# Middle and scan stages of a two-part model block: orders written out, every silu by tanh, casts and outer products moved between engines

## The chip, the cores and the metric

The kernel runs on the 8 cores of one Trainium2 chip. Each core holds 2 of the 16 batches and works alone. The metric is the device time of the slowest core in microseconds.

## The reference

The first part is a graph attention layer with four iterations. The second, which the change touches, is a causal convolution, a norm and a clipped linear scan:

```python
xc = silu(conv(x @ W_in.T + t_emb)); xn = layernorm(xc)
Bm, Cm, dt = split(xn @ W_xproj.T)
Ad = 1 + 0.01 * tanh(dt @ W_dt.T + b_dt) * A
h = clip(h * Ad[:, None] + Bd[:, None] * xt[None, :], -10, 10)
y = (ct . h) + D * xn
out = x + y * silu(gate) @ W_out.T
```

There are 128 steps, 16 states and 256 channels to each of the two batches.

## The kernel before

Five engine programs, each an order written out by hand, wait for each other by semaphores. Behind the eight attention slots comes the middle stage of a batch b: `convolve(b)` on TensorE, a silu (for batch 0 by tanh on ScalarE with `silu_product`, for batch 1 by Silu in `convolved`), the norm, `project`, then `step_size`, `decay`, `inverse_decay`, and `products`, a running product of inverse decays (`inv`). `first_part`, `left_over`, `second_part` and `all_parts` split it into three bf16 parts (`Y3`), which carry the clip bounds. `input_weights` makes `BT`, and `running_sums` makes `TRI`, the triangle scaled by a capped norm.

The scan stage goes over 16 units u of four groups of channels; 0 to 7 belong to batch 0. For a unit, `outer` writes E (the outer product of `XN` and `BT`) on VectorE, GpSimd or ScalarE; TensorE's `upper(u)` sums it over time with four float32 products with `TRI` and adds the upper bound; ScalarE's `upper(u)` copies that to `HI`; `lower(u)` on TensorE adds the lower bound; `scan(u)` on VectorE (line 989) clips with running max and min into one of `NV` buffers V; `weighted(u)` on GpSimd (line 279) multiplies by `CR`; `collect(u)` on TensorE sums over states. `first_states` makes the first column of a batch, for which `UCUT` is a clip. The dictionary `side` puts the small works of batch 1 between the units. Line 300 is the helper of all matmuls, 680, 683 and 677 those of VectorE's tensor_scalar, scalar_tensor_tensor and tensor_tensor, and 1071 that of ScalarE.

Of the kernel before, what the change touches and what calls it, by code (L numbers as in the profile page):

```python
# [17 lines left out]
ALU = mybir.AluOpType  # L18
# [29 lines left out]
XS_GAIN = (2, 1)  # L48
MAGIC = 1597463007.0
ROOT_STEPS = 3  # L50
NV = 4
WARM = (8, 3, 2, 2, 2, 8)
ACT_UNITS = 11
# [32 lines left out]
def build_program(nc, xT, adj, w128, mask, rows, ind, bits, small, w16, out):  # L86
    with ExitStack() as ctx:
# [90 lines left out]
        TH = sb("TH", [P, DI])  # L178
# [33 lines left out]
        def row(name, a=0, b=None):  # L212
# [15 lines left out]
            conv_product conv_tanh gate_product xs_ready gate_ready stats_ready moments_ready centred  # L228
# [69 lines left out]
        def _(pe):  # L298
# [223 lines left out]
            def upper(u):  # L522

                k = u % NBANKS
                if u >= NBANKS:
                    pe.wait_ge(s["v_ready"], u - NBANKS + 1)
                elif u < B:
                    pe.wait_ge(s["gate_ready"], u + 1)
# [4 lines left out]
                for g in range(GU):  # L533
                    if u == 0 and g == 0:
                        pe.wait_ge(s["e_pool_ready"], 1)
                    elif u == 0 and g == GU // 2:
                        wait_e(pe, u)
                    mm(bank[k][:, g * S:(g + 1) * S], E[:, u, g * P:(g + 1) * P], TRI[:, u // UPB, :], g == 0, False)
# [14 lines left out]
            def collect(u):  # L553
# [61 lines left out]
            def project_out(b, c):  # L615
# [3 lines left out]
                if c == OC - 1:  # L619
# [28 lines left out]
            first_inputs_everywhere(0)  # L648
            project(1)
            turn_products(0)  # L650
            stay_warm(WARM[5], 3)
            first_factors(0)

            side = {0: lambda: rows_of_bc(0), 1: lambda: (weights_everywhere(0), linear_part(0)),
                    4: lambda: (skip_part(0), add_linear(0), first_inputs(1), turn_decay(1)),
                    5: lambda: (first_inputs_everywhere(1), turn_products(1)), 6: lambda: first_factors(1),
                    7: lambda: rows_of_bc(1), 8: lambda: (weights_everywhere(1), linear_part(1)), 10: lambda: (skip_part(1), add_linear(1))}
            for u in range(UNITS):
# [5 lines left out]
                if u >= 4:  # L664
                    collect(u - 4)
            lower(UNITS - 1)
            for c in range(OC):
                project_out(0, c)
            for u in range(UNITS - 4, UNITS):
                collect(u)  # L670
            for c in range(OC):
                project_out(B - 1, c)

        @block.vector
        def _(v):
# [236 lines left out]
            def first_states(b):  # L912
# [4 lines left out]
                ts(UCUT[:, b, :], UNEG[:, b, :], bank[6 + b][:, 194:195], bank[6 + b][:, 193:194], ALU.max, ALU.min).then_inc(s["ucut_ready"], 1)  # L917
# [39 lines left out]
            ahead = list(E_ORDER["dve"])  # L957

            def next_outer():
                if ahead:  # L960
                    u = ahead.pop(0)
                    if u == UPB:
                        v.wait_ge(s["bt_ready"], B)
                        v.wait_ge(s["xn_ready"], B)
                    outer(nc.vector, u).then_inc(s["e_dve_ready"], 1)
# [6 lines left out]
            def gate(b, c):  # L972
# [3 lines left out]
                tt(Z[:, b, c * S:(c + 1) * S], y, GATE[:, b, c * S:(c + 1) * S], ALU.mult).then_inc(s["z_ready"], 1)  # L976
# [5 lines left out]
            def scan(u):  # L982
# [6 lines left out]
                nc.vector.tensor_tensor_scan(V[:, u % NV, :], bank[u % NBANKS], HI[:, u, :], 0.0, ALU.max, ALU.min).then_inc(s["v_ready"], 1)  # L989
# [13 lines left out]
            normed(0)  # L1003
            step_times_a(0)
# [4 lines left out]
            first_part(0)  # L1009
            left_over(0)  # L1010
            input_weights(0)
            running_sums(0)
            second_part(0)
            growth(0)
            all_parts(0)
            output_weights(0)
            first_states(0)
            next_outer()
            spread(1)
            next_outer()  # L1020
            moments(1)
            variance(1)
            scan(0)
            centre(1)
            projections(1)
            scan(1)
            causal(0)
# [4 lines left out]
            scan(2)  # L1032
            own_group(1)
            products(1)
            scan(3)
            first_part(1)
            left_over(1)
            second_part(1)
            growth(1)
            input_weights(1)  # L1040
            output_weights(1)
# [27 lines left out]
        def _(act):  # L1069
# [99 lines left out]
            def upper(u):  # L1169
                act.wait_ge(s["hi_product"], u + 1)  # L1170
                a_(HI[:, u, :].rearrange("p (g t) -> p g t", t=S)[:, :, 1:],
                   bank[u % NBANKS].rearrange("p (g t) -> p g t", t=S)[:, :, 1:], ACT.Copy).then_inc(s["hi_ready"], 1)

            def outer_state(b, n):

                o = E[:, ACT_UNITS:UNITS, :].rearrange("p u (g n c) -> p (u g) n c", n=NST, c=CG)[:, :, n, :]
                return a_(o, XN[:, b, (ACT_UNITS - b * UPB) * GU * CG:].rearrange("p (g c) -> p g c", c=CG), ACT.Copy, scale=BT[:, b, n:n + 1])

            def first_rows(b):
# [3 lines left out]
                   ACT.Copy, scale=CLIP).then_inc(s["first_rows_ready"], 1)  # L1183
                act.wait_ge(s["bt_ready"], b + 1)
# [3 lines left out]
            first_rows(0)  # L1188
            side = {0: lambda: keep_rows(0), 1: lambda: keep_weights(0), 2: lambda: step_size(1), 3: lambda: squares(1), 5: lambda: first_rows(1),
                    7: lambda: keep_rows(1), 8: lambda: keep_weights(1)}  # L1190
            for u in range(UNITS):
# [3 lines left out]
                if 6 <= u < 10:
                    if u == 6:
                        act.wait_ge(s["bt_ready"], B)
                    for n in range((u - 6) * NST // 4, (u - 5) * NST // 4):
                        outer_state(1, n).then_inc(s["e_act_ready"], 1)

        @block.gpsimd
        def _(pool):
# [46 lines left out]
            pool.wait_ge(s["bt_ready"], 1)  # L1249
            pool.wait_ge(s["xn_ready"], 1)  # L1250
# [119 lines left out]
```

## Time and profile before

| | |
|---|---|
| median of 3 runs | 114.59 us (114.5 to 114.78) |
| profiled execution | 114.21 us |
| its span on the slowest core | 112.4 us |
| PE, DVE, ACT, POOL busy | 98.0, 71.9, 36.3, 36.4 us |

The 1.81 us between span and time lie around the program. PE's busy time takes in pipelined matmuls and 25 idle ones that keep the clock, so it does not say that TensorE is at its peak.

### The profile page before, as it was taken

The numbers are of one execution on the slowest core, as the hardware profiler recorded it, in microseconds if no ns is written. First come the engines' busy times: TensorE is split into PE (matmuls) and PEld (weight loads), VectorE is DVE, ScalarE is ACT, GpSimd is POOL, SyncE is SP. The second block draws the span as 40 slices with busy tenths as digits, with TensorE's granted clock in tenths as the row PEclk, the third lists the DMA queues.
The fourth block names the chain that finished last, engine by engine and source line by source line (L and its number), as shares of the span: only waits on it lengthen the run. The fifth ranks groups of instructions, "written<-read, shape, count | busy, mean of one in ns | idle before, by whom it ended". The sixth has DMA issues, their size and how long they took to land.

```text
span 112.4 us, 1975 instructions; the slowest of 8 cores (109.7 to 112.4 us)
## 1 busy us (share of the span) xinstructions
PE 98.0 (87%) x733; PEld 72.5 (65%) x733; DVE 71.9 (64%) x190; ACT 36.3 (32%) x104; POOL 36.4 (32%) x54
## 2 busy tenths in 40 slices
PE   6996999799999999999989979934959994999961
PEld 2543897678878879786867648823736672675631
DVE  5402431768769778765637788989097996176781
ACT  5030001233433332422674035600252984123200
POOL 2000101000192000000204924299942786247640
PEclk9999999999999999999999999998599999999998
DMA  3799950000000000000000000000000000000001
GB/s 42 147 258 290 296 208 13 0 6 3 0 0 0 6 3 0 0 0 6 0 0 0 0 0 0 6 3 0 0 0 0 0 9 0 0 0 0 0 6 47
DMA packets 1948, 3.79 MB, mean 34 GB/s; under 512 B 241, under 2 KB 1154, under 8 KB 1938
## 3 DMA queue, kind: packets, MB, share of 16 engines
q1 hardware_dynamic: 1440, 3.21, 10.6%
q10 hardware_dynamic: 498, 0.44, 1.2%
q8 instruction: 6, 0.10, 0.3%
q14 instruction: 4, 0.03, 0.1%
HBM read 3.52 MB, written 0.13 MB: 33 GB/s over the span
## 4 chain that ended last, share of the span: by engine, by line
PE 67%; DVE 11%; DMA 8%; issue 6%; POOL 3%; ACT 2%; ACTq 0%; DVEq 0%; POOLq 0%
PE banks L300 65%; DMA ADJ<-adj 8%; DVE V L989 2%; POOL E L274 2%; DVE ES L760 1%; DVE TRI L680 1%; POOL HI L279 1%; DVE UCUT L680 1%; PE banks L399 1%; DVE HI L279 1%; ACT L1071 1%; PE banks L493 1%; DVE NM L680 1%; DVE E L274 1%; ACT JUNK L1071 0%
## 5 line engine op out<-in xcount | busy, mean ns | idle before, releaser
L989 DVE TENSOR_TENSOR_SCAN V<-banks,HI 128x512 f32<-128x512 f32 x16 | 19.2, 1212 | 7.2 <-PE banks L300 7.2
L279 POOL TENSOR_TENSOR HI<-V,CR 128x512 f32<-128x512 f32 x15 | 19.7, 1323 | 11.2 <-DVE V L989 11.1
L300 PE MATMUL banks<-TRI,E 128*128 128x128 f32 x128 | 19.2, 295 | 0.2 <-DVE E L274 0.2
L300 PEld LDWEIGHTS banks<-TRI,E 128*128 128x128 f32 x128 | 16.5, 200 | 3.1 <-issue 2.7
L1071 ACT ACTIVATE HI<-banks 128x508 f32<-128x508 f32 x16 | 9.5, 594 | 26.4 <-PE banks L300 26.3
L300 PE MATMUL banks<-idle 128*128 128x512 bf16 x25 | 10.0, 547 | 1.0 <-DVE idle L685 1.0
L300 PE MATMUL banks<-HI,W 128*32 128x128 f32 x128 | 6.7, 286 | 4.4 <-POOL HI L279 4.3
L300 PE MATMUL banks<-Y,BITS 128*128 128x512 bf16 x32 | 10.2, 395 | 0.1
L760 DVE TENSOR_REDUCE ES<-banks 128x128 f32<-128x512 f32 x8 | 5.5, 691 | 6.0 <-PE banks L300 6.0
L300 PE MATMUL banks<-XC,W 128*128 128x128 f32 x44 | 9.3, 294 | 0.0
L1237 POOL TENSOR_TENSOR root<-root_of,consts 128x1 f32<-128x1 f32 x2 | 1.1, 563 | 23.2 <-DVE root_of L680 23.2
L300 PEld LDWEIGHTS banks<-HI,W 128*32 128x32 f32 x128 | 2.6, 108 | 8.3 <-POOL HI L279 4.7
L300 PEld LDWEIGHTS banks<-XC,W 128*128 128x128 f32 x44 | 6.9, 198 | 0.1
L274 POOL TENSOR_TENSOR E<-XN,BT 128x512 f32<-128x512 f32 (+1 forms) x7 | 6.5, 942 | 1.6 <-DVE BT L677 1.6
L1071 ACT ACTIVATE PT<-banks 128x128 f32<-128x128 f32 x8 | 2.2, 278 | 12.1 <-PE banks L399 12.1
L300 PEld LDWEIGHTS banks<-idle 128*128 128x128 bf16 x25 | 3.0, 135 | 4.6 <-issue 2.9
L1071 ACT ACTIVATE E<-XN,BT 128x160 f32<-128x160 f32 x16 | 5.5, 416 | 0.0
L300 PE MATMUL banks<-XT,W 128*128 128x128 f32 (+1 forms) x22 | 5.1, 314 | 0.0
L683 DVE SCALAR_TENSOR_TENSOR PP<-banks,W,PL 128x128 f32<-128x128 f32 x8 | 2.8, 350 | 3.0 <-PE banks L300 2.9
L1071 ACT ACTIVATE VT<-banks,pvb,pv 128x128 f32<-128x128 f32 x8 | 3.6, 453 | 3.1 <-PE banks L300 3.1
L1071 ACT ACTIVATE EX<-EL,nmax 128x128 f32<-128x128 f32 x8 | 3.2, 402 | 3.5 <-DVE nmax L769 3.5
L1216 POOL TENSOR_SCALAR nA<-nA 128x16 f32<-128x16 f32 x1 | 0.3, 287 | 12.4 <-ACT nA L1071 12.4
(180 smaller groups left out, 190.5 us busy)
## 6 DMA issues: line engine op xcount, KB each, us to landing
ROWS<-rows SPq DMA_DIRECT2D x1, 912.0 KB, 11.4
W<-w SPq DMA_DIRECT2D x2, 384.0 KB, 7.1
W<-w SPq DMA_DIRECT2D x1, 512.0 KB, 11.3
W<-w SPq DMA_DIRECT2D x1, 320.0 KB, 10.1
W<-w SPq DMA_DIRECT2D x1, 288.0 KB, 9.8
XT<-xT ACTq DMA_DIRECT2D x1, 128.0 KB, 6.2
ADJ<-adj ACTq DMA_DIRECT2D x1, 128.0 KB, 8.5
W<-w SPq DMA_DIRECT2D x1, 128.0 KB, 9.1
```

What stands on the lines that cost most here:

```text
L274: return e.tensor_tensor(E[:, u, first * P:(first + groups) * P].rearrange("p (g n c) -> p g n c", n=NST, c=CG), x4, b4, ALU.mult)
L279: return e.tensor_tensor(HI[:, u, :].rearrange("p (g t) -> p g t", g=GU), V[:, u % NV, :].rearrange("p (g t) -> p g t", g=GU), CR[:, u // ...
L300: return nc.tensor.matmul(o, a, b, start=start, stop=stop, **k)
L399: nc.tensor.transpose(bank[U_BANK[n % B]][:, TP], PR[:, n, :], ident).then_inc(s["p_turned"], 1)
L493: x = nc.tensor.transpose(bank[4 + b][:, c * S:(c + 1) * S], XS[:, b, c * P:(c + 1) * P], ident)
L680: return nc.vector.tensor_scalar(o, a, s1, s2, op0) if op1 is None else nc.vector.tensor_scalar(o, a, s1, s2, op0, op1)
L683: return nc.vector.scalar_tensor_tensor(out=o, in0=a, scalar=sc, in1=b, op0=op0, op1=op1)
L760: nc.vector.tensor_reduce(ES[:, n, :], banks[:, 0:TYPES, cols(n % B)].rearrange("p k j -> p j k"), AX.X, ALU.max).then_inc(s["es_ready"], 1)
L989: nc.vector.tensor_tensor_scan(V[:, u % NV, :], bank[u % NBANKS], HI[:, u, :], 0.0, ALU.max, ALU.min).then_inc(s["v_ready"], 1)
L1071: return nc.scalar.activation(o, i, f, bias=bias, scale=scale, **k)
L1216: ts(nA[:, 1, :], nA[:, 0, :], -0.01, None, ALU.mult).then_inc(s["na_ready"], 1)
L1237: tt(root[:, 0, b:b + 1], root_of[:, 0, b:b + 1], consts[:, 3:4], ALU.pow).then_inc(s["norm_root"], 1)
```

## The change

Every silu is now a tanh on ScalarE and one product on VectorE (`silu_product`, `silu_gate`; the gate's factor 0.5 goes into `gate`'s product, and `XS_GAIN` is 2 for both batches). `TRI` and the casts p1 and p2 are made by ScalarE. `UCUT` is a scalar_tensor_tensor with one bound broadcast from PSUM. E of units 0 and 8 to 10 is made on VectorE, 1 to 4 and 11 on GpSimd, the rest on ScalarE in two runs. `collect` stands in fours, V has six buffers, and the orders are written out anew.

```diff
-XS_GAIN = (2, 1)
+XS_GAIN = (2, 2)
 MAGIC = 1597463007.0
 ROOT_STEPS = 3
-NV = 4
+NV = 6
 WARM = (8, 3, 2, 2, 2, 8)
-ACT_UNITS = 11
+ACT_RUNS = ((5, 8), (12, 16))
 NBANKS = 4
...
-            if u >= ACT_UNITS:
+            if any(lo <= u < hi for lo, hi in ACT_RUNS):
                 return "act"
-            return "dve" if u in (1, 2, 8, 9, 10) else "pool"
+            return "dve" if u in (0, 8, 9, 10) else "pool"
...
-            condition(1)
             turn(last)
             kept_context(last)
+            condition(1)
+            context(last)
             turn_convolved(0)
-            context(last)
             gate(0)
             project(0)
             convolve(1)
+            turn_decay(0)
+            first_inputs(0)
+            gate(1)
+            first_inputs_everywhere(0)
+            turn_products(0)
+            stay_warm(WARM[5], 2)
             turn_convolved(1)
-            gate(1)
-            first_inputs(0)
-            turn_decay(0)
-            first_inputs_everywhere(0)
             project(1)
-            turn_products(0)
-            stay_warm(WARM[5], 3)
-            first_factors(0)
-
-            side = {0: lambda: rows_of_bc(0), 1: lambda: (weights_everywhere(0), linear_part(0)),
-                    4: lambda: (skip_part(0), add_linear(0), first_inputs(1), turn_decay(1)),
-                    5: lambda: (first_inputs_everywhere(1), turn_products(1)), 6: lambda: first_factors(1),
-                    7: lambda: rows_of_bc(1), 8: lambda: (weights_everywhere(1), linear_part(1)), 10: lambda: (skip_part(1), add_linear(1))}
+
+            side = {0: lambda: first_factors(0), 1: lambda: (rows_of_bc(0), first_inputs(1)),
+                    2: lambda: (weights_everywhere(0), linear_part(0), turn_decay(1), first_inputs_everywhere(1)), 3: lambda: turn_products(1),
+                    4: lambda: (skip_part(0), add_linear(0)), 5: lambda: first_factors(1), 6: lambda: rows_of_bc(1),
+                    7: lambda: (weights_everywhere(1), linear_part(1), collects(0, 4)), 9: lambda: (skip_part(1), add_linear(1)),
+                    11: lambda: collects(4, 8), 13: lambda: [project_out(0, c) for c in range(OC)], 15: lambda: collects(8, 12)}
             for u in range(UNITS):
                 upper(u)
                 if u >= 1:
                     lower(u - 1)
                 if u in side:
                     side[u]()
-                if u >= 4:
-                    collect(u - 4)
             lower(UNITS - 1)
-            for c in range(OC):
-                project_out(0, c)
-            for u in range(UNITS - 4, UNITS):
-                collect(u)
-            for c in range(OC):
-                project_out(B - 1, c)
+            collects(12, UNITS - 1)
+            project_out(B - 1, 0)
+            collect(UNITS - 1)
+            project_out(B - 1, 1)
 
         @block.vector
...
+            def running_sums(b):
+
+                act.wait_ge(s["cap_root"], b + 1)
+                act.wait_ge(s["w6_loaded"], 16)
+                a_(TRI[:, b, :], w("tri"), ACT.Copy, scale=root[:, 1, b:b + 1]).then_inc(s["tri_ready"], 1)
+
+            def first_part(b):
+
+                act.wait_ge(s["inv_ready"], b + 1)
+                a_(p1[:, b, :], inv[:, b, :], ACT.Copy).then_inc(s["p1_ready"], 1)
+
+            def second_part(b):
+                act.wait_ge(s["rest_ready"], b + 1)
+                a_(p2[:, b, :], rest[:, b, :], ACT.Copy).then_inc(s["p2_ready"], 1)
...
+            outer_pool(1)
+            outer_pool(2)
+            norm_root(1)
+            outer_pool(3)
+            outer_pool(4)
             for c in range(OC):
                 reorder(0, c)
             skip(0)
-            side = {3: lambda: reorder(1, 0), 4: lambda: reorder(1, 1), 5: lambda: skip(1)}
-            ahead = E_ORDER["pool"][1:]
-            for u in ahead[:1]:
-                outer(nc.gpsimd, u).then_inc(s["e_pool_ready"], 1)
-            norm_root(1)
-            for u in ahead[1:2]:
-                outer(nc.gpsimd, u).then_inc(s["e_pool_ready"], 1)
+            weigh(0)
             cap_root(1)
-            for u in ahead[2:]:
-                outer(nc.gpsimd, u).then_inc(s["e_pool_ready"], 1)
-            for u in range(UNITS - 1):
-                if u in side:
-                    side[u]()
-                pool.wait_ge(s["cr_ready"], u // UPB + 1)
-                pool.wait_ge(s["v_ready"], u + 1)
-                weighted(nc.gpsimd, u).then_inc(s["q_ready"], 1)
+            weigh(1)
+            weigh(2)
+            weigh(3)
+            outer_pool(11)
+            weigh(4)
+            reorder(1, 0)
+            weigh(5)
+            reorder(1, 1)
+            weigh(6)
+            skip(1)
+            for u in range(7, UNITS - 1):
+                weigh(u)
 
```

On TensorE, behind the first-column factors of batch 0 (`FIRST`), there stood before (Y3 is the bounds, BCR the turned rows of BT and CT):

```order
L598 MATMUL banks<-IDENT,BT 16x128 [waits start_ready,ct_ready]
L599 MATMUL banks<-IDENT,CT 16x128
L300 MATMUL banks<-TRI,E 128x128 [waits e_dve_ready,gate_ready]
L300 MATMUL banks<-TRI,E 128x128 x3
L300 MATMUL banks<-Y3,BITS 128x512
L300 MATMUL banks<-Y3,BITS 128x512 [waits hi_ready]
L300 MATMUL banks<-BCR,SMALL 128x128 [waits bc_kept]
L300 MATMUL banks<-BCR 128x128 [waits at_ready]
L300 MATMUL banks<-TRI,E 128x128 [waits e_dve_ready]
L300 MATMUL banks<-TRI,E 128x128 x3
L300 MATMUL banks<-Y3,BITS 128x512
L300 MATMUL banks<-Y3,BITS 128x512 [waits hi_ready]
```

Now, at the same place:

```order
L304 MATMUL banks<-Y3,BITS 128x512
L304 MATMUL banks<-Y3,BITS 128x512 [waits hi_ready]
L608 MATMUL banks<-IDENT,BT 16x128 [waits start_ready,ct_ready]
L609 MATMUL banks<-IDENT,CT 16x128
L304 MATMUL banks<-consts,XN 128x1 [waits xn_ready]
L304 MATMUL banks<-consts,XN 128x1
L304 MATMUL banks<-TRI,E 128x128 [waits e_pool_ready,gate_ready]
L304 MATMUL banks<-TRI,E 128x128 x3
L304 MATMUL banks<-Y3,BITS 128x512
L304 MATMUL banks<-Y3,BITS 128x512 [waits hi_ready]
```

The product with XN, which waits for the norm of batch 1, has moved from behind unit 4 to ahead of unit 2.

On VectorE, from the first scan (V) on, before:

```order
L989 SCALAR_TENSOR_TENSOR V<-banks,HI 128x512 [waits start_ready,lo_product]
L683 SCALAR_TENSOR_TENSOR CEN<-XS,mv,ROWS 128x256
L683 SCALAR_TENSOR_TENSOR PRJ<-banks,root,PB 128x48 [waits affine_ready,proj_product,norm_root]
L989 SCALAR_TENSOR_TENSOR V<-banks,HI 128x512 [waits lo_product]
L677 TENSOR_TENSOR MT<-banks,TRI 128x128 [waits tri_ready,mt_product]
L683 SCALAR_TENSOR_TENSOR XN<-CEN,root,ROWS 128x256 [waits centred,norm_root]
L677 TENSOR_TENSOR tha<-th,nA 128x16 [waits na_ready,th_ready]
L680 TENSOR_SCALAR adec<-tha 128x16 [waits tha_ready]
L890 RECIPROCAL ia3<-adec 128x48 [waits a_ready]
L989 SCALAR_TENSOR_TENSOR V<-banks,HI 128x512 [waits lo_product]
L677 TENSOR_TENSOR XSEL<-GMASK,banks 128x32 [waits gmask_ready,xfirst_product]
L897 SCALAR_TENSOR_TENSOR inv<-banks,zero 48x128 [waits zeroed,ia_turned]
L989 SCALAR_TENSOR_TENSOR V<-banks,HI 128x512 [waits lo_product]
```

and now:

```order
L986 SCALAR_TENSOR_TENSOR V<-banks,HI 128x512 [waits start_ready,lo_product]
L689 SCALAR_TENSOR_TENSOR XN<-CEN,root,ROWS 128x256 [waits centred,norm_root]
L683 TENSOR_TENSOR tha<-th,nA 128x16 [waits na_ready,th_ready]
L686 TENSOR_SCALAR adec<-tha 128x16 [waits tha_ready]
L901 RECIPROCAL ia3<-adec 128x48 [waits a_ready]
L986 SCALAR_TENSOR_TENSOR V<-banks,HI 128x512 [waits lo_product]
L683 TENSOR_TENSOR XSEL<-GMASK,banks 128x32 [waits gmask_ready,xfirst_product]
L908 SCALAR_TENSOR_TENSOR inv<-banks,zero 48x128 [waits zeroed,ia_turned]
L683 TENSOR_TENSOR MT<-banks,TRI 128x128 [waits tri_ready,mt_product]
L689 SCALAR_TENSOR_TENSOR rest<-p1,W,inv 48x128 [waits p1_ready]
L986 SCALAR_TENSOR_TENSOR V<-banks,HI 128x512 [waits lo_product]
```

The second scan stands behind the norm and decay of batch 1, and the left-over part (`rest`), which waits for p1, stands ahead of the third.

On GpSimd, behind the skip product (XD), the last outer products and the first weighted units before:

```order
L1232 TENSOR_TENSOR XD<-XQ,ROWS 128x256 [waits xq_ready]
L274 TENSOR_TENSOR E<-XN,BT 128x512
L1237 TENSOR_TENSOR root<-root_of,consts 128x1 [waits variance_ready]
L274 TENSOR_TENSOR E<-XN,BT 128x512
L1242 TENSOR_SCALAR root_of<-ssq 128x1 [waits squares_summed]
L1244 TENSOR_TENSOR root<-root_of,consts 128x1 [waits square_capped]
L274 TENSOR_TENSOR E<-XN,BT 128x512 x3
L279 TENSOR_TENSOR HI<-V,CR 128x512 [waits v_ready,cr_ready] x3
```

and now:

```order
L1270 TENSOR_TENSOR XD<-XQ,ROWS 128x256 [waits xq_ready]
L283 TENSOR_TENSOR HI<-V,CR 128x512 [waits v_ready,cr_ready]
L1280 TENSOR_SCALAR root_of<-ssq 128x1 [waits squares_summed]
L1282 TENSOR_TENSOR root<-root_of,consts 128x1 [waits square_capped]
L283 TENSOR_TENSOR HI<-V,CR 128x512 [waits v_ready,cr_ready] x3
L278 TENSOR_TENSOR E<-XN,BT 128x512 [waits xn_ready,bt_ready]
L283 TENSOR_TENSOR HI<-V,CR 128x512 [waits v_ready,cr_ready]
L1264 COPY XQ<-XN 128x4x4x8 [waits xn_ready]
```

Three outer products in a row ahead of the first weighted unit are gone; one stands between the fourth and the fifth.

## Rows read from the trace of the kernel before

**Rows 1.** One-microsecond slices while and after TensorE stood: busy by engine, granted clock.

```profile
76.00:77.00 1.00, 0.00 (x0) 0.00 (x0) 0.96 (x2) 0.00 (x0) 1.00 (x2) 1.00 0.00 0
...
78.00:79.00 1.00, 1.00 (x5) 1.00 (x6) 0.75 (x1) 0.00 (x0) 1.00 (x2) 0.50 0.00 0
```

**Rows 2.** Timeline, TensorE standing, and what stood beside it.

```profile
73.06 3.12 POOL L274 TENSOR_TENSOR E<-XN,BT 128x512 f32<-128x512 f32 x3
...
76.14 3.77 POOL L279 TENSOR_TENSOR HI<-V,CR 128x512 f32<-128x512 f32 x3
76.29 1.25 DVE L683 SCALAR_TENSOR_TENSOR rest<-p,W,inv 48x128 f32<-48x128 bf16 x1
...
77.45 0.50 PE L300 MATMUL banks<-HI,W 128*32 128x128 f32 x8 [3.41 <-POOL HI L279]
...
83.04 1.29 POOL L279 TENSOR_TENSOR HI<-V,CR 128x512 f32<-128x512 f32 x1 [1.45 <-DVE V L989]
83.06 1.36 DVE L680 TENSOR_SCALAR TRI<-W,root 128x128 f32<-128x128 f32 x1
...
95.03 0.68 PE L300 MATMUL banks<-IDENT,XD 128*128 128x128 f32 x4 [1.54 <-issue]
```

**Rows 3.** Timeline, middle stage.

```profile
55.49 1.28 ACT L1071 ACT_TABLE_LOAD   x1
...
58.28 0.21 ACT L1071 ACTIVATE th<-PRJ 128x16 f32<-128x16 f32 x1
...
61.10 1.90 PE L300 MATMUL banks<-idle 128*128 128x512 bf16 x8
61.20 0.17 DVE L677 TENSOR_TENSOR BT<-PRJ,banks 128x16 f32<-128x16 f32 x1
...
63.46 1.16 PE L300 MATMUL banks<-TRI,E 128*128 128x128 f32 x8
```

**Rows 4.** Timeline, first units of the scan stage.

```profile
66.04 1.13 PE L300 MATMUL banks<-TRI,E 128*128 128x128 f32 x8 [0.20 <-DVE E L274]
...
67.00 0.59 PE L300 MATMUL banks<-Y,BITS 128*128 128x512 bf16 x2
...
67.64 1.22 DVE L989 TENSOR_TENSOR_SCAN V<-banks,HI 128x512 f32<-128x512 f32 x1 [0.54 <-PE banks L300]
...
69.59 1.05 PE L300 MATMUL banks<-TRI,E 128*128 128x128 f32 x8
69.79 1.22 DVE L989 TENSOR_TENSOR_SCAN V<-banks,HI 128x512 f32<-128x512 f32 x1 [0.38 <-PE banks L300]
...
70.91 1.05 PE L300 MATMUL banks<-TRI,E 128*128 128x128 f32 x8
...
71.11 0.48 DVE L683 SCALAR_TENSOR_TENSOR XN<-CEN,root,ROWS 128x256 f32<-128x256 f32 x1
...
72.28 1.16 DVE L989 TENSOR_TENSOR_SCAN V<-banks,HI 128x512 f32<-128x512 f32 x1
...
73.22 0.60 PE L300 MATMUL banks<-consts,XN 1*128 1x1 f32 x4
```

**Rows 5.** Timeline, a VectorE outer product and the GpSimd ones beside it, ScalarE's parts.

```profile
83.45 1.37 ACT L1071 ACTIVATE E<-XN,BT 128x160 f32<-128x160 f32 x4
...
86.52 2.33 DVE L989 TENSOR_TENSOR_SCAN V<-banks,HI 128x512 f32<-128x512 f32 x2
...
87.88 4.67 POOL L279 TENSOR_TENSOR HI<-V,CR 128x512 f32<-128x512 f32 x3 [2.86 <-DVE V L989]
...
88.77 0.93 DVE L274 TENSOR_TENSOR E<-XN,BT 128x512 f32<-128x512 f32 x1
```

**Rows 6.** Timeline, the second half.

```profile
98.32 1.16 PE L300 MATMUL banks<-TRI,E 128*128 128x128 f32 x8
...
100.20 1.16 PE L300 MATMUL banks<-TRI,E 128*128 128x128 f32 x8
...
105.58 2.34 DVE L989 TENSOR_TENSOR_SCAN V<-banks,HI 128x512 f32<-128x512 f32 x2 [0.65 <-PE banks L300]
```

More of the change, by code:

```diff
@@ L534, in upper @@
                     if u == 0 and g == 0:
-                        pe.wait_ge(s["e_pool_ready"], 1)
+                        pe.wait_ge(s["e_dve_ready"], 1)
                     elif u == 0 and g == GU // 2:
                         wait_e(pe, u)
-                    mm(bank[k][:, g * S:(g + 1) * S], E[:, u, g * P:(g + 1) * P], TRI[:, u // UPB, :], g == 0, False)
+                    mm(scan_bank(u)[:, g * S:(g + 1) * S], E[:, u, g * P:(g + 1) * P], TRI[:, u // UPB, :], g == 0, False)
                 if u == 0:
@@ L564, in collect, with collects @@
                     x.then_inc(s["y_product"], 1)
+            def collects(a, b):
+                for u in range(a, b):
+                    collect(u)
             def skip_part(b):
@@ L916, in first_states @@
                 v.wait_ge(s["uneg_ready"], b + 1)
-                ts(UCUT[:, b, :], UNEG[:, b, :], bank[6 + b][:, 194:195], bank[6 + b][:, 193:194], ALU.max, ALU.min).then_inc(s["ucut_ready"], 1)
+                stt(UCUT[:, b, :], UNEG[:, b, :], bank[6 + b][:, 194:195], bank[6 + b][:, 193:194].broadcast_to((P, NGRP)), ALU.max, ALU.min
+                    ).then_inc(s["ucut_ready"], 1)
                 v.wait_ge(s["ucut_ready"], b + 1)
@@ L955, in output_weights, with outer_dve @@
                 tt(CT[:, b, :], PRJ[:, b, NST:2 * NST], at[:, b, :], ALU.mult).then_inc(s["ct_ready"], 1)
[L957 to L964, printed above, removed]
+            def outer_dve(u):
+                v.wait_ge(s["bt_ready"], u // UPB + 1)
+                v.wait_ge(s["xn_ready"], u // UPB + 1)
+                if u == 0:
+                    for first in (0, GU // 2):
+                        outer(nc.vector, 0, first, GU // 2).then_inc(s["e_dve_ready"], 1)
+                else:
                     outer(nc.vector, u).then_inc(s["e_dve_ready"], 1)
@@ L1008, in _ @@
             products(0)
-            first_part(0)
+            silu_product(1)
+            input_weights(0)
+            outer_dve(0)
             left_over(0)
-            input_weights(0)
-            running_sums(0)
-            second_part(0)
+            spread(1)
+            all_parts(0)
+            moments(1)
+            variance(1)
             growth(0)
-            all_parts(0)
             output_weights(0)
             first_states(0)
[L1018 to L1023, printed above, removed]
+            silu_gate(1)
             centre(1)
             projections(1)
-            scan(1)
-            causal(0)
+            scan(0)
             normed(1)
@@ L1031, in _ @@
             inverse_decay(1)
-            scan(2)
+            scan(1)
             own_group(1)
             products(1)
-            scan(3)
[L1036 to L1041, printed above, removed]
+            causal(0)
+            left_over(1)
+            scan(2)
+            input_weights(1)
+            growth(1)
+            output_weights(1)
+            scan(3)
+            all_parts(1)
+            outer_dve(8)
             scan(4)
-            all_parts(1)
-            running_sums(1)
+            outer_dve(9)
+            scan(5)
             first_states(1)
-            next_outer()
-            scan(5)
             scan(6)
-            next_outer()
+            outer_dve(10)
             scan(7)
-            next_outer()
+            causal(1)
             scan(8)
@@ L1062, in _ @@
             weighted(nc.vector, UNITS - 1).then_inc(s["q_last_ready"], 1)
+            result(0)
             gate(B - 1, 0)
             gate(B - 1, 1)
-            result(0)
             result(B - 1)
@@ L1125, in _, with conv_tanh @@
             exponentials(SLOTS - 1)
-            act.wait_ge(s["conv_product"], 1)
-            a_(TH[:], bank[CONV_BANK[0]][:, 0:DI], ACT.Tanh, scale=0.5).then_inc(s["conv_tanh"], 1)
-            def convolved(b):
+            def conv_tanh(b):
                 act.wait_ge(s["conv_product"], b + 1)
-                a_(XS[:, b, :], bank[CONV_BANK[b]][:, 0:DI], ACT.Silu).then_inc(s["xs_ready"], 1)
+                a_(TH[:, b, :], bank[CONV_BANK[b]][:, 0:DI], ACT.Tanh, scale=0.5).then_inc(s["conv_tanh"], 1)
             def turned(b):
@@ L1136, in turned, with gate_tanh @@
                 a_(XST[:, b, :], bank[4 + b][:, 0:OC * S], ACT.Copy).then_inc(s["xst_ready"], 1)
-            def gates(b):
+            def gate_tanh(b):
                 act.wait_ge(s["gate_product"], b + 1)
-                a_(GATE[:, b, :], bank[b][:, 0:OC * S], ACT.Silu).then_inc(s["gate_ready"], 1)
+                a_(GATE[:, b, :], bank[b][:, 0:OC * S], ACT.Tanh, scale=0.5).then_inc(s["gate_tanh"], 1)
             def step_size(b):
@@ L1171, in upper, with outer_states, first_decays @@
                 a_(HI[:, u, :].rearrange("p (g t) -> p g t", t=S)[:, :, 1:],
[L1172 to L1179, printed above, removed]
+                   scan_bank(u).rearrange("p (g t) -> p g t", t=S)[:, :, 1:], ACT.Copy).then_inc(s["hi_ready"], 1)
+            def outer_states(b, first, count):
+                act.wait_ge(s["bt_ready"], b + 1)
+                lo, hi = ACT_RUNS[b]
+                for n in range(first, first + count):
+                    o = E[:, lo:hi, :].rearrange("p u (g n c) -> p (u g) n c", n=NST, c=CG)[:, :, n, :]
+                    x = XN[:, b, (lo - b * UPB) * GU * CG:(hi - b * UPB) * GU * CG].rearrange("p (g c) -> p g c", c=CG)
+                    a_(o, x, ACT.Copy, scale=BT[:, b, n:n + 1]).then_inc(s["e_act_ready"], 1)
+            def first_decays(b):
                 act.wait_ge(s["ia_ready"], b + 1)
@@ L1183, in first_rows, with first_inputs @@
                    ACT.Copy, scale=CLIP).then_inc(s["first_rows_ready"], 1)
+            def first_inputs(b):
                 act.wait_ge(s["bt_ready"], b + 1)
@@ L1186, in first_rows @@
                    ACT.Copy).then_inc(s["first_rows_ready"], 1)
[L1188 to L1191, printed above, removed]
-                upper(u)
-                if u in side:
-                    side[u]()
[L1195 to L1199, printed above, removed]
+            conv_tanh(0)
+            keep_turned(SLOTS - 1)
+            turned(0)
+            gate_tanh(0)
+            step_size(0)
+            squares(0)
+            conv_tanh(1)
+            first_decays(0)
+            running_sums(0)
+            first_part(0)
+            gate_tanh(1)
+            first_inputs(0)
+            second_part(0)
+            turned(1)
+            outer_states(0, 0, 2)
+            upper(0)
+            step_size(1)
+            outer_states(0, 2, 2)
+            upper(1)
+            keep_rows(0)
+            squares(1)
+            keep_weights(0)
+            outer_states(0, 4, 3)
+            upper(2)
+            first_decays(1)
+            outer_states(0, 7, 3)
+            upper(3)
+            first_part(1)
+            outer_states(0, 10, 3)
+            upper(4)
+            second_part(1)
+            outer_states(0, 13, 3)
+            running_sums(1)
+            first_inputs(1)
+            upper(5)
+            outer_states(1, 0, 2)
+            upper(6)
+            keep_rows(1)
+            outer_states(1, 2, 2)
+            upper(7)
+            keep_weights(1)
+            outer_states(1, 4, 3)
+            upper(8)
+            outer_states(1, 7, 3)
+            upper(9)
+            outer_states(1, 10, 3)
+            upper(10)
+            outer_states(1, 13, 3)
+            for u in range(11, UNITS):
+                upper(u)
         @block.gpsimd
@@ L1248, in _, with outer_pool, weigh @@
             cap_root(0)
-            pool.wait_ge(s["bt_ready"], 1)
-            pool.wait_ge(s["xn_ready"], 1)
-            for first in (0, GU // 2):
-                outer(nc.gpsimd, 0, first, GU // 2).then_inc(s["e_pool_ready"], 1)
+            def outer_pool(u):
+                pool.wait_ge(s["bt_ready"], u // UPB + 1)
+                pool.wait_ge(s["xn_ready"], u // UPB + 1)
+                outer(nc.gpsimd, u).then_inc(s["e_pool_ready"], 1)
+            def weigh(u):
+                pool.wait_ge(s["cr_ready"], u // UPB + 1)
+                pool.wait_ge(s["v_ready"], u + 1)
+                weighted(nc.gpsimd, u).then_inc(s["q_ready"], 1)
+            outer_pool(1)
[3 more added lines that the diff above has]
+            outer_pool(4)
             for c in range(OC):
```

55 lines of the change are left out of this document (20 added, 35 removed).

## Prediction

> **What bounds the kernel now.** The chain that ended last lies mostly on TensorE, but its busy share is no peak, so I read the stage where the change works from the timeline, scan by scan. The scans are one to a unit; s0 starts at 67.64, s1 at 69.79, s2 at 72.28 [rows 4]. The row of two at 86.52 holds s5 and s6, so s6 starts at half of its 2.33 later, 87.69 [rows 5]; the row of two at 105.58 holds s14 and s15, so s15 starts at 106.75 [rows 6]. From s0 to s6 six units take 20.05 us (3.3 each), from s6 to s15 nine take 19.06 (2.1 each). What is the floor of a unit? Without a collect, two outer-product groups of TensorE start 1.32 apart, 69.59 and 70.91 [rows 4]; with one, 98.32 and 100.20, which is 1.88 [rows 6]. VectorE's scan is 1.22 and GpSimd's weighted product 1.26. So the end is TensorE's own pace, and the first six units are stalls.
>
> The stalls: TensorE stood 3.41 us at 77.45 for the first weighted product, which stood on GpSimd behind three outer products of 3.12 us [rows 2]. In the slice from 76 nothing ran on TensorE, and in the slice from 78 the granted clock is 0.50 (1.2 in place of 2.4 GHz) [rows 1]. A second stall goes with `TRI` of batch 1, 1.36 on VectorE at 83.06; a third ended at 95.03, 1.54 us that the row puts to issue, where the skip products wait for the causal product [rows 2].
>
> VectorE's operations in that stage are long where GpSimd runs. `rest` took 1.25 and ended at 77.54; GpSimd's weighted product that began at 76.14 ended at about 77.40, a third of 3.77 [rows 2]. `TRI` (1.36) began at 83.06 and ended at 84.42, GpSimd's at 84.33 [rows 2]. An outer product on VectorE took 0.93, and the three weighted products around it took 4.67 in place of 3.77 [rows 5, 2]: each holds the other up. `TRI` was issued 0.02 behind GpSimd's and lost; so the two take turns, one instruction each.
>
> **The change, part by part.** *Middle stage.* The table load of 1.28 at 55.49 goes, and tanh of the step size, at 58.28 behind it and behind the gate and the second silu [rows 3], may follow its input at about 56.6, since it now stands ahead of the second convolution's tanh. VectorE gets a gate product of about 0.40 ahead of the decay. The chain to `BT` then gives 60.05 where it stood at 61.20 [rows 3]: 1.15 earlier (bounds: 1.68 if the gate product slips into a gap, 0.5 if both batches' convolution holds the turned decay).
>
> That gain is not kept. Unit 0 on TensorE now stands behind `project(1)`, this behind ScalarE's copy of the turned XS, this behind p2, this behind `rest` on VectorE, and this behind both halves of E of unit 0. GpSimd starts E of unit 1 at the same signal. Taking turns with GpSimd's 1.04 (a third of 3.12 [rows 2]): first half to 60.55, GpSimd to 61.6, second half to 61.9, GpSimd to 62.9, `rest` to 63.05; p2 0.3, copy 0.4, project 0.45: unit 0 at 64.2, where it was 63.46 [rows 3]. If VectorE's two go through together, unit 0 comes at 63.05, when the idle matmuls (1.90 at 61.10 [rows 3], now from 59.9) and the projection let it. From unit 0 to s0 it was 4.18. Now unit 1 no longer waits for the first column, and s0 is set by VectorE: the first column, gate product (0.40), centring, projections; I take 3.85. So s0 at 68.05: **+0.4** (bounds -0.4 and +1.3).
>
> *s0 to s6.* The first stall goes: the three outer products are no longer ahead of the weighted products, and nothing collects before unit 7. In its place stand serial loops. s0 to s1: unit 2 waits for `first_inputs(1)`, this for XN of batch 1, this for s0. The scan 1.13, XN 0.48 [rows 4] and its signal, the inputs' products 0.53 of their 0.60 [rows 4], and from the start of a unit (66.04) to its scan (67.64) 1.60 [rows 4]: 3.85, where 2.15 stood. s1 to s2: `rest` waits for p1 on ScalarE, which stands behind the copy of unit 3, for which TensorE first waits for XSEL behind s1. XSEL is there at +1.35, unit 3 done with its upper bound at +2.9, copied at +3.6, cast at +3.95, `rest` at +4.25 where GpSimd is in the way a little: 4.25, where 2.49 stood. s2 to s3: scan 1.13, BT, at and CT 0.65: 1.85, or 2.65 where CT meets the weighted product of unit 2; before, 2.14. s3 to s4: scan, Y3 and E of unit 8: 2.1, or 3.2 where E waits for a turn. s4 to s5: scan and E of unit 9, 1.75. s5 to s6: TensorE waits for the first column of batch 1 ahead of the turned rows, and these stand ahead of unit 7: scan 1.13, three small operations 0.85, rows 0.3, unit 1.6: 3.95, or 4.9 where the last of the three meets GpSimd. The sum is 17.75 with no turn lost and 20.6 with all; I take the middle, 19.2, against 20.05: **-0.85**.
>
> At this place the Trainium skill speaks against the change: the page SBUF — State Buffer, section Who interferes with whom, says that a VectorE operation with two SBUF inputs contends with any GpSimd one that reads SBUF, and that the shared pair is an exclusive lock. `rest` and the outer product of VectorE have two such inputs, and the trace agrees (1.25 and 0.93). Moving the casts and TRI away would by that rule not free `rest`, Y3, CT or the outer products, and the sum by it is the 20.6.
>
> *ScalarE.* It takes four casts of 0.3, two TRI, and 32 outer-product parts instead of 16. Four of the old parts took 1.37 at 83.45 [rows 5], 0.34 each; 32 of at most that are 11 us in 50, in gaps of an engine that was 36.3 busy of 112.4. They are hidden, but the first 16 must be done ahead of unit 5: by the loops above at s2 + 2.1, when TensorE has stood 0.8 us, and s4 is later than what this allows. If that cover is gone it costs at most these 0.8. Bias copies and the `UCUT` form cost nothing seen: the latter is the same size, and it takes one SBUF input fewer than any that waited.
>
> *Clock.* The stand of 3.41 us was followed by a slice at 0.50 [rows 1]; a unit's 1.0 us of products then took 1.78. The new stand ahead of s6 is 2 to 4.8 us, while that of 1.54 ended at full clock. From none to 1.5 us; I take **+0.4**.
>
> *s6 to s15.* Collects in fours save the change of operands twice in a unit. A unit alone is 1.32, a collect about 0.36. Behind s6: bounds' products of batch 1 0.55, four collects 1.55, unit 8 1.6: 3.7; s8 1.45; s9 with the skip products 2.2; s10 1.4; s11 with four collects 3.0; s12 1.4; s13 with the output projection 1.8; s14 1.35; s15 behind four collects 1.9. The sum is 18.2 with the third stall (1.54) gone, against 19.06: **-0.85**. The bounds are -1.5 and 0. Six buffers matter only here: a scan waits for the weighted product of six units ago, so the collects late do not hold it. The end behind s15 keeps its chain (last weighted product, collect, gate, projection, result): 0.
>
> **The sum.** 0.4 - 0.85 + 0.4 - 0.85 = -0.9. The profiled execution took 114.21 (its span of 112.4 and 1.81 around it), 0.38 below the median of 114.59. 114.59 - 0.9 is 113.7.
>
> **The rivals.** (a) *Turns are rarely lost.* Were VectorE's operations mostly to find the shared way free, s0 would be 0.4 earlier than before, s0 to s6 17.75 (-2.3) and the clock stay up: -0.4 - 2.3 - 0.85 = -3.55, or 111.0. For it: GpSimd has fewer operations ahead of s3. Against: `rest` waited its full 1.25. (b) *Turns are lost throughout, slower.* The place is VectorE from s2 to s6 and the price 20.6 - 20.05 = +0.55, with +1.3 at s0, 1.5 for the clock that falls in the wait of 4.8 us ahead of s6, and -0.85: +2.5, or 117.1. One mechanism decides it, GpSimd's lock against VectorE; it turns the sign when it costs over 0.9 us more than I took, about one turn lost. By the skill's rule this is the case. (c) *The waits only change place:* the serial loops eat exactly what the stalls give: within 0.3%. (d) *The change doesn't do what it says:* the table load stays because Tanh has another set than Copy or Square. The row at 53 to 55 with tanh ahead of any load speaks against it; it would cost up to 1.28 in the middle stage, 115.0.
>
> **How the numbers follow.** My forecast 0.40, (a) 0.20, (b) 0.22, (c) 0.14, (d) 0.04. A measurement of this kernel tells about 0.3% (0.34 us) from no change. Faster takes in the forecast's greater part (0.36) and (a): 0.56. Same is (c) and 0.02 of the forecast: 0.16. Slower is (b), (d) and the 0.02 left: 0.28 with rounding. The range reaches from (a) at 111.0 to near (b): 110.8 to 116.6. The forecast's own is 112.5 to 114.6.
>
> **What would show it.** One table load, none at 55; BT at about 60; unit 0 at about 64; s0 at 68, s1 3.85 behind it; `rest` and E of units 0, 8, 9 longer than 0.34 and 0.68 where GpSimd is busy; TensorE standing ahead of unit 2 and ahead of the turned rows of batch 1, a clock below 1.00 behind the latter; 18.2 from s6 to s15. It is wrong if unit 0 starts by 63, or if s0 to s6 is below 18 or above 20.6.

## The result, and the profile after

The changed kernel takes 120.73 us (median of 4, 120.24 to 121.69) where the kernel before takes 114.69 (median of 4): a ratio of 1.051, with a 95% interval of 1.047 to 1.055, for which the 121.69 is left out, because one die of the chip was slower in it. The forecast was 113.7 with a range to 116.6; the time lies outside, on the other side of no change.

From the page of the changed kernel: its head, the granted clock (tenths), and the group that takes most of TensorE's time in the scan stage:

```profile
span 119.0 us, 1999 instructions; the slowest of 8 cores (115.7 to 119.0 us)
...
PEclk9985558999999999999995555559996569999997
...
L304 PE MATMUL banks<-TRI,E 128*128 128x128 f32 x128 | 22.8, 334 | 0.7 <-ACT E L1063 0.7
```

The group of outer products had 19.2 us and 295 ns of one before; now the same 128 take 22.8 and 334. Nothing in them changed but the clock: the row of the clock has two stretches of fives and sixes in its second half. (The stretch near its start lies in the first part, which the change leaves alone; cores of both kernels have one there, three before and five now, and the comparison below starts behind it.) The kernel before, in slices of five microseconds on core 2, had only a 0.77 and a 0.89 in the second half of its work. Slices of the changed kernel, in order PE, PEld, DVE, ACT and POOL busy, then the granted clock:

```profile
60.00:65.00 5.00, 3.44 (x20) 2.58 (x18) 2.48 (x8) 1.68 (x5) 3.78 (x5) 0.78 0.00 0
65.00:70.00 5.00, 3.73 (x15) 2.60 (x15) 3.42 (x10) 1.77 (x7) 1.09 (x3) 0.50 0.00 0
70.00:75.00 5.00, 5.00 (x19) 3.81 (x19) 1.79 (x4) 0.86 (x5) 0.14 (x1) 0.50 0.00 0
75.00:80.00 5.00, 5.00 (x20) 3.92 (x20) 1.76 (x6) 3.62 (x13) 3.12 (x4) 0.51 0.00 2
...
85.00:90.00 5.00, 1.66 (x14) 1.17 (x14) 4.10 (x6) 0.86 (x2) 4.34 (x5) 1.00 0.00 0
90.00:95.00 5.00, 5.00 (x45) 3.40 (x44) 1.81 (x2) 2.43 (x8) 1.85 (x2) 0.52 0.01 2
95.00:100.00 5.00, 4.78 (x30) 3.94 (x30) 2.60 (x4) 2.81 (x8) 1.63 (x2) 0.80 0.00 0
```

From 65 to 80 and from 90 to 95 TensorE is granted 0.50 to 0.52, that is 1.2 of 2.4 GHz, and from 70 on it is busy for all of these slices: it works at half speed, it doesn't wait. In 85 to 90 it stands for two thirds of the time. The middle stage, whose rows answer to [rows 3]:

```profile
50.38 0.16 DVE L779 RECIPROCAL rsum<-sums 128x1 f32<-128x1 f32 x1 [0.63 <-ACT EX L1063]
...
58.31 0.17 DVE L683 TENSOR_TENSOR BT<-PRJ,banks 128x16 f32<-128x16 f32 x1
...
58.52 1.63 DVE L278 TENSOR_TENSOR E<-XN,BT 128x256 f32<-128x256 f32 x2
58.56 2.51 POOL L278 TENSOR_TENSOR E<-XN,BT 128x512 f32<-128x512 f32 x2 [1.72 <-DVE BT L683]
...
60.07 1.15 DVE L689 SCALAR_TENSOR_TENSOR rest<-p,W,inv 48x128 f32<-48x128 bf16 x1
...
61.88 0.65 PE L304 MATMUL banks<-WXC,XST 128*128 128x48 f32 x4 [1.56 <-ACT XST L1063]
...
62.36 1.60 PE L304 MATMUL banks<-TRI,E 128*128 128x128 f32 x8
```

`BT` comes at 58.31, and unit 0 at 62.36. Each core starts its work at another time, so I count from the last reciprocal of the attention, at 50.38 here, and on core 2 of the kernel before, the core of [rows 3], at 52.24:

```profile
52.24 0.16 DVE L773 RECIPROCAL rsum<-sums 128x1 f32<-128x1 f32 x1 [0.63 <-ACT EX L1071]
```

`BT` stood at 8.96 behind it and stands at 7.93: 1.03 earlier. Unit 0 stood at 11.22 and stands at 11.98. The gain is eaten between the two rows on VectorE: E of unit 0 takes 1.63 in two halves, GpSimd's two products 2.51 instead of two thirds of 3.12 [rows 2], and `rest` 1.15; TensorE's projection waits 1.56 for ScalarE's copy (XST) that stands behind them.

The scans, whose starts answer to [rows 4], [rows 5] and [rows 6], on VectorE:

```profile
68.23 1.22 DVE L986 TENSOR_TENSOR_SCAN V<-banks,HI 128x512 f32<-128x512 f32 x1 [1.10 <-PE banks L304]
...
73.79 1.22 DVE L986 TENSOR_TENSOR_SCAN V<-banks,HI 128x512 f32<-128x512 f32 x1 [3.18 <-PE banks L304]
...
79.20 1.21 DVE L986 TENSOR_TENSOR_SCAN V<-banks,HI 128x512 f32<-128x512 f32 x1
...
81.77 1.21 DVE L986 TENSOR_TENSOR_SCAN V<-banks,HI 128x512 f32<-128x512 f32 x1
...
83.97 1.22 DVE L986 TENSOR_TENSOR_SCAN V<-banks,HI 128x512 f32<-128x512 f32 x1
...
86.45 1.21 DVE L986 TENSOR_TENSOR_SCAN V<-banks,HI 128x512 f32<-128x512 f32 x1
...
91.78 1.22 DVE L986 TENSOR_TENSOR_SCAN V<-banks,HI 128x512 f32<-128x512 f32 x1 [2.61 <-PE banks L304]
...
97.40 1.22 DVE L986 TENSOR_TENSOR_SCAN V<-banks,HI 128x512 f32<-128x512 f32 x1 [3.81 <-PE banks L304]
...
101.40 2.54 DVE L986 TENSOR_TENSOR_SCAN V<-banks,HI 128x512 f32<-128x512 f32 x2 [1.27 <-PE banks L304]
...
105.25 2.54 DVE L986 TENSOR_TENSOR_SCAN V<-banks,HI 128x512 f32<-128x512 f32 x2 [1.31 <-PE banks L304]
...
109.89 3.88 DVE L986 TENSOR_TENSOR_SCAN V<-banks,HI 128x512 f32<-128x512 f32 x3 [1.91 <-PE banks L304]
```

These rows are s0 to s7, s9 with s10, s11 with s12, and s13 to s15. So s15 starts at about 112.5 (3.88 less one of 1.24, behind 109.89). Laid beside core 6 of the kernel before, the same core, where the rows read

```profile
51.22 0.16 DVE L773 RECIPROCAL rsum<-sums 128x1 f32<-128x1 f32 x1 [0.63 <-ACT EX L1071]
...
67.37 1.22 DVE L989 TENSOR_TENSOR_SCAN V<-banks,HI 128x512 f32<-128x512 f32 x1 [0.54 <-PE banks L300]
...
86.27 2.33 DVE L989 TENSOR_TENSOR_SCAN V<-banks,HI 128x512 f32<-128x512 f32 x2
...
105.33 2.34 DVE L989 TENSOR_TENSOR_SCAN V<-banks,HI 128x512 f32<-128x512 f32 x2 [0.65 <-PE banks L300]
```

the legs are:

| leg | before | after | difference | forecast |
|---|---|---|---|---|
| last reciprocal to s0 | 16.15 | 17.85 | +1.70 | +0.4 |
| s0 to s6 | 20.07 | 23.55 | +3.5 | -0.45 with the clock |
| s6 to s15 | 19.06 | 20.8 | +1.7 | -0.85 |
| s15 to the last result (before, on core 2: [rows 6] and 110.18; after: 116.73) | 3.43 | 4.2 | +0.8 | 0 |

The sum is +7.7; this core came to the last reciprocal 0.84 earlier, and its span went from 112.2 to 119.0, +6.8.

Where TensorE waits now, and for whom:

```profile
69.89 1.01 PE L304 MATMUL banks<-consts,XN 1*128 1x1 f32 x4 [1.27 <-DVE XN L689]
...
82.37 1.13 PE L304 MATMUL banks<-TRI,E 128*128 128x128 f32 x8 [0.66 <-ACT E L1063]
...
88.13 1.04 DVE L683 TENSOR_TENSOR HI<-UCUT,UNEG 128x32 f32<-128x32 f32 x1
...
89.32 0.27 PE L608 MATMUL banks<-IDENT,BT 128*16 128x128 f32 x1 [3.34 <-DVE HI L683]
...
107.72 0.27 DVE L689 SCALAR_TENSOR_TENSOR Z<-banks,GATE 128x128 f32<-128x128 f32 x1
...
108.03 0.49 PE L304 MATMUL banks<-Z,W 128*128 128x128 f32 x2 [1.28 <-DVE Z L689]
...
114.94 0.49 PE L304 MATMUL banks<-Z,W 128*128 128x128 f32 x2 [0.62 <-DVE Z L689]
...
115.36 0.42 PE L304 MATMUL banks<-HI,W 128*32 128x128 f32 x8
...
116.73 0.29 DVE L683 TENSOR_TENSOR OUT<-banks,X 128x128 f32<-128x128 f32 x1 [0.58 <-PE banks L304]
```

At 69.89 TensorE waited 1.27 for XN of batch 1, at 82.37 0.66 for ScalarE's outer products, at 89.32 3.34 for the first column of batch 1. The last operation of that column took 1.04, with GpSimd's weighted product (1.26 from 87.85) beside it. At 108.03 it waited 1.28 for the gate product that stands on VectorE behind s12. At 115.36 the last collect ran, behind a projection (0.62 of waiting at 114.94) that before stood behind it.

### The profile page after: what moved, and what is told of

Its sections match the earlier page's. It is cut to its first block, busy times and chain, and to the rows that moved or that the text cites. A ratio compares the mean times of both kernels' runs of the same rounds, so it can differ in the third digit from the quotient of the medians.

```text
span 119.0 us, 1999 instructions; the slowest of 8 cores (115.7 to 119.0 us)
## 1 busy us (share of the span) xinstructions
PE 102.7 (86%) x733; PEld 78.9 (66%) x733; DVE 70.2 (59%) x187; ACT 39.9 (34%) x124; POOL 36.1 (30%) x52
## 4 chain that ended last, share of the span: by engine, by line
PE 67%; DVE 15%; issue 6%; DMA 5%; ACT 2%; POOL 2%; ACTq 0%; DVEq 0%; POOLq 0%
PE banks L304 65%; DMA ADJ<-adj 5%; DVE V L986 3%; DVE E L278 2%; DVE ES L766 1%; POOL HI L283 1%; DVE rest L689 1%; DVE HI L683 1%; DVE XN L689 1%; ACT E L1063 1%; ACT L1063 1%; DVE Z L689 1%; PE banks L403 1%; DVE NM L686 1%; PE banks L515 1%
## 5 line engine op out<-in xcount | busy, mean ns | idle before, releaser
L283 POOL TENSOR_TENSOR HI<-V,CR 128x512 f32<-128x512 f32 x15 | 20.3, 1353 | 24.5 <-DVE V L986 15.6
L304 PE MATMUL banks<-TRI,E 128*128 128x128 f32 x128 | 22.8, 334 | 0.7 <-ACT E L1063 0.7
L304 PEld LDWEIGHTS banks<-TRI,E 128*128 128x128 f32 x128 | 20.3, 238 | 2.2 <-issue 1.7
L304 PE MATMUL banks<-Y,BITS 128*128 128x512 bf16 x32 | 12.0, 458 | 0.0
L1063 ACT ACTIVATE E<-XN,BT 128x96 f32<-128x96 f32 (+1 forms) x32 | 10.1, 376 | 0.0
L304 PE MATMUL banks<-idle 128*128 128x512 bf16 x25 | 9.0, 499 | 1.0 <-DVE idle L691 1.0
L304 PE MATMUL banks<-HI,W 128*32 128x128 f32 x128 | 5.6, 314 | 0.8 <-POOL HI L283 0.8
L278 POOL TENSOR_TENSOR E<-XN,BT 128x512 f32<-128x512 f32 x5 | 5.7, 1149 | 1.7 <-DVE BT L683 1.7
L304 PEld LDWEIGHTS banks<-HI,W 128*32 128x32 f32 x128 | 3.7, 124 | 2.6 <-issue 1.3
L278 DVE TENSOR_TENSOR E<-XN,BT 128x512 f32<-128x512 f32 (+1 forms) x5 | 4.4, 894 | 0.0
```

What stands on the lines that cost most here:

```text
L278: return e.tensor_tensor(E[:, u, first * P:(first + groups) * P].rearrange("p (g n c) -> p g n c", n=NST, c=CG), x4, b4, ALU.mult)
L283: return e.tensor_tensor(HI[:, u, :].rearrange("p (g t) -> p g t", g=GU), V[:, u % NV, :].rearrange("p (g t) -> p g t", g=GU), CR[:, u // ...
L304: return nc.tensor.matmul(o, a, b, start=start, stop=stop, **k)
L1063: return nc.scalar.activation(o, i, f, bias=bias, scale=scale, **k)
```

## The experiments

No further kernel was run in this study: there is only the comparison of the two kernels. The cores of one run serve in its place, since they ran the same code at another clock for a while. This is an observation, not an experiment, and what it can't tell is left open below.

On core 4 of the changed kernel the scans stood so:

```profile
51.94 0.16 DVE L779 RECIPROCAL rsum<-sums 128x1 f32<-128x1 f32 x1 [0.63 <-ACT EX L1063]
...
59.87 0.17 DVE L683 TENSOR_TENSOR BT<-PRJ,banks 128x16 f32<-128x16 f32 x1
...
68.12 1.21 DVE L986 TENSOR_TENSOR_SCAN V<-banks,HI 128x512 f32<-128x512 f32 x1
...
72.89 1.22 DVE L986 TENSOR_TENSOR_SCAN V<-banks,HI 128x512 f32<-128x512 f32 x1 [2.41 <-PE banks L304]
...
78.31 1.21 DVE L986 TENSOR_TENSOR_SCAN V<-banks,HI 128x512 f32<-128x512 f32 x1
...
84.57 1.21 DVE L986 TENSOR_TENSOR_SCAN V<-banks,HI 128x512 f32<-128x512 f32 x1
...
89.53 1.23 DVE L986 TENSOR_TENSOR_SCAN V<-banks,HI 128x512 f32<-128x512 f32 x1 [2.66 <-PE banks L304]
```

and its granted clock (third number from the end) in slices:

```profile
64.00:66.00 2.00, 2.00 (x16) 1.67 (x16) 0.32 (x2) 0.59 (x1) 2.00 (x3) 1.00 0.00 0
66.00:68.00 2.00, 1.53 (x12) 0.99 (x11) 1.93 (x6) 0.00 (x0) 1.66 (x4) 1.00 0.00 0
68.00:70.00 2.00, 0.24 (x2) 0.24 (x3) 1.96 (x6) 1.75 (x6) 0.00 (x0) 1.00 0.00 0
70.00:72.00 2.00, 2.00 (x13) 1.87 (x13) 0.45 (x1) 0.24 (x2) 0.00 (x0) 0.68 0.00 0
...
88.00:90.00 2.00, 2.00 (x7) 1.10 (x7) 0.47 (x1) 0.98 (x3) 0.50 (x2) 0.50 0.00 0
```

`BT` is 7.93 behind the reciprocal here as on core 6. From there to s0 this core, at full clock until 70, takes 8.25; core 6, at 0.50 from 63 on, takes 9.92. From s0 to s6 core 4 takes 21.41 and core 6 23.55. So core 6 is 1.7 and 2.1 us longer in these two legs, though a part of the 2.1 is turns that VectorE lost to GpSimd on core 6 alone: E of unit 9 took 1.42 there (at 85.11) and 0.66 on core 4 (at 83.99). With the clock of core 4 the first leg is 16.18: against 16.15 on core 6 before, which itself was at half clock there for some 3.4 us, or against 15.40 on core 2 before ([rows 3, 4]: 67.64 less 52.24), +0.8. And core 4 too spent 70.7 to 77.5 and 87.8 to 94.4 at half clock, so its s0 to s6 is not free of it: s1 to s2, at half clock on both, is 5.42 and 5.41. On core 5, whose clock came back at 74.5, it is 4.40:

```profile
74.15 1.22 DVE L986 TENSOR_TENSOR_SCAN V<-banks,HI 128x512 f32<-128x512 f32 x1 [3.18 <-PE banks L304]
...
78.55 1.21 DVE L986 TENSOR_TENSOR_SCAN V<-banks,HI 128x512 f32<-128x512 f32 x1
```

All eight cores of both profiles, from the last reciprocal to the start of the last result, beside the time at half clock behind 56 us:

| cores | at half clock | reciprocal to s0 | s0 to s6 | to the last result |
|---|---|---|---|---|
| before, 0 to 5 and 7 | 3.6 to 6.8 | 15.4 | 19.9 to 20.2 | 57.8 to 58.1 |
| before, 6 | 7.3 | 16.15 | 20.1 | 58.7 |
| after, 0, 1 and 4 | 13.6 to 13.7 | 16.2 | 21.4 to 21.7 | 62.5 to 62.6 |
| after, 2, 3, 5 and 7 | 17.1 | 17.2 to 17.3 | 20.9 to 21.1 | 63.2 to 63.4 |
| after, 6 | 23.9 | 17.85 | 23.55 | 66.35 |

Of the changed kernel, the cores with more half clock are the longer ones; s0 to s6 alone is shorter on cores 2, 3, 5 and 7, whose clock came back by 76, than on 0, 1 and 4, whose clock fell later and came back later.

What the clock took can be estimated from rows at its two levels. The eight products of a unit (one row of `banks<-TRI,E`) take 1.16 at full clock [rows 6] and 2.08 at half, as in this row of core 6:

```profile
70.82 2.08 PE L304 MATMUL banks<-TRI,E 128*128 128x128 f32 x8
...
92.82 1.94 PE L304 MATMUL banks<-HI,W 128*32 128x128 f32 x32
```

From their start to the unit's scan it is 1.60 at full clock [rows 4] and 2.97 at half (70.82 to 73.79). The four collects take 1.94 here and 1.08 at full clock (at 102.61). Each loop of core 6 priced so, by its own rows: half clock took 1.8 us of s0 to s1 (1.4 in unit 2 and 0.4 in the products with XN), 1.1 of s1 to s2 (unit 3 up to its copy), 0.6 of s5 to s6 (unit 7, at half clock for a part) and 2.45 of s6 to s7 (turned rows, collects and unit 8: 5.72 instead of 3.27). With the 1.7 ahead of s0 that is an estimate of 7.7 us. Less this, core 6 would take 58.7 from the reciprocal to the last result. On core 4 the same working gives 5.2 us, and 62.5 less 5.2 is 57.3. Core 2 before took 57.9, and less its own half clock (some 1.4: 2.08 and 1.06 in the unit behind the stall for 1.16 and 0.59) 56.5. So by this estimate some 3.8 of the 4.5 us between these two cores go with the clock, and about 0.8 with the waits and turns in their new places. No run had the changed order at full clock throughout, so the estimate is not tested, and neither is why the clock fell.

## Why the prediction was wrong

**What bounds the kernel: right for before, short for after.** I took TensorE's own pace for the floor at 1.32 us for a unit and 1.88 with a collect, both read at full clock. At half clock the products of a unit alone take 2.08.

**Middle stage: right.** `BT` 1.15 earlier was forecast, 1.03 came. Unit 0 was forecast 0.74 later than before (64.2 against 63.46) and is 0.76 later counted from the reciprocal; that it starts at 62.36, ahead of the 63 which was to show the prediction wrong, comes from this core's earlier start. The turns between the two engines went as laid out, and the rule of the Trainium skill (SBUF — State Buffer, Who interferes with whom) agrees with the rows: `rest`, which reads two tiles, took 1.15 beside GpSimd, and 0.34 at 78.93 with none beside it. `UCUT`, made with a bound from PSUM, took 0.25, which is the size that the small operations beside it have. The reason given for it, one input in SBUF fewer than any operation that waited, doesn't hold: the cast p2, with one such input, took 1.18 before, at 77.57.

**s0: +0.4 forecast.** With the clock up (core 4), against core 2 before, at full clock too, it came to +0.8, which is inside the bounds (-0.4 to +1.3) and twice the value I took; at half clock, on core 6 against core 6, it was +1.7. The step that failed here is the clock's.

**s0 to s6: the loops were right at full clock, and priced at no other.** s0 to s6 is 20.9 to 23.55 on the eight cores, all above the 20.6 that was to show the prediction wrong. s0 to s1 was forecast at 3.85 and is 4.8 on core 4 and 5.6 on core 6; s1 to s2 4.25, and 4.4 where the clock came back in it (core 5), 5.4 where it didn't; s2 to s3 1.85 to 2.65 and 2.57; s3 to s4 2.1 to 3.2 and 2.20; s4 to s5 1.75 and 2.48 on core 6, 1.71 on core 4; s5 to s6 3.95 to 4.9 and 4.6 to 5.3. The loops that hold units of TensorE's products are the long ones. Less the 3.55 that the estimate above gives to the clock, core 6 took 20.0, inside the stated 17.75 to 20.6 and 0.8 above the middle of 19.2. With that rest go turns lost. Of the three that the prediction named, two came, `CT` (1.18) and the first column (1.04); E of unit 8 took 0.67, and E of unit 9, which it didn't name, took 1.42. These three are 2.6 us longer than without GpSimd beside them.

**The clock: the failing term.** I put it at +0.4 for one stand ahead of s6, with 1.5 as its most. On core 6 it was 17 us at half clock from 63 on and 7 from 90 on, and by the estimate above 7.7 us of time, on core 4 5.2, against 1.4 on core 2 before: 3.8 to 6.3 us more, where I had 0.4. The price of a stretch was read too low as well: the 1.78 that the prediction gives for a unit's products behind the stall is the row of their weight loads; the row of the products, at 77.88, has 2.08 against 1.16. Over all cores, in one-microsecond slices from 56 to 112, the time at half clock was 3.6 to 7.3 us before (the 7.3 on core 6, which also had 3.4 us of it from 60 to 64) and is 13.6 to 23.9 now. On cores 2, 3, 5, 6 and 7 the first fall came 1 to 2 us behind the end of a stand of only 1.56 us ahead of the projection; on cores 0, 1 and 4, with the same stand, it came some 7 us behind it, after the wait for XN (2.2). I had taken the stand of 1.54 that kept its full clock [rows 2] as a sign that short ones are free. One row was no ground for this, and the middle stage and s0 to s2 were priced as if the clock stayed up in them.

**s6 to s15: wrong.** I had -0.85 and it is +1.7. s6 to s7 was forecast at 3.7 and is 5.6: a unit's products took 2.08 instead of 1.16 [rows 6], and the four collects 1.94, which had been put at 1.55 and take 1.08 at full clock. A second piece I overlooked: `project_out(0)` is ahead of unit 14 now, and needs the gate product that VectorE makes behind s12, 1.28 of waiting. s12 to s13 is 3.3 where I had 1.8. Less the 2.45 of the clock the leg is 18.3, beside the forecast's 18.2, but that is partly luck: collects cheaper by 0.5 for each four make up for this wait. And the fours didn't fail: s9 to s10 and s13 to s15 stand 1.3 apart, the unit's own length.

**The end: wrong, 0 forecast and 0.8 measured, on every core.** The last collect stands behind `project_out(1, 0)`, and this behind the gate product, which stands behind the result of batch 0 on VectorE. I had read only the operations' lengths and not the place of the collect.

**The rivals.** (b), turns lost and the clock down, 117.1, was the right one in its direction and kind; its clock term of 1.5 was too small, and it lacks the two waits. (a) and (c) did not come, nor (d): the timeline shows no table load in the middle stage. My range ended at 116.6, below (b)'s own 117.1, though it held 0.22 of the chance.

**Left open.** Why the clock fell where it did; that giving TensorE the XN products later (behind unit 4, as before) would keep it up; and that the output projection and the last collect in their old places would give back the 1.3 and 0.8. None of it was tried.

## What to carry to other kernels

Here an order whose longest waits of TensorE in these stages were 3.41, 1.54 and 1.43 us (core 2) had 3.6 to 7.3 us of half clock on its cores, and an order with waits of 3.34, 1.56, 1.28 and 1.27 (core 6) had 13.6 to 23.9. The price of a wait is then not its length alone but also what the clock does to the products behind it. When a wait is moved, price the loop behind it at both clock levels, and let the range reach to the slow one. Check each product that is moved ahead for what it waits on at its new place, down to the last unit.

## What the runs showed of the hardware that was not expected

The half clock outlived the standing by far: on core 6 TensorE was busy for all of 70 to 80 and was granted 0.50 and 0.51 in it, while before it came back on core 2 after some 3.6 us, of which one slice stands in [rows 1]. And the same code, with the same stand of the projection, kept the full clock on core 4 and lost it on core 6. Nor does a stand of TensorE go before every fall: core 6 of the kernel before fell to half clock at 60.7, and between 45 and 64 TensorE's only wait that its trace lists is one of 0.5 us.
